# Per-head norm roots on GpSimd as a power, rotation on VectorE, a ternary compare in short pieces, and a new order of work

### What does this kernel compute?

```python
def xattn(h, memory, mask, norm_w, wq, wk, wv, wo, wg):     # 16 heads of 16
    x = rmsnorm(h, norm_w)
    q, k, v = heads(x @ wq.T), heads(memory @ wk.T), heads(memory @ wv.T)
    attn = softmax(where(mask, q k^T * 16**-0.5, -inf))
    return sigmoid(x @ wg.T) * (merge(attn v) @ wo.T)

def ternary_linear(x, w):                                    # groups of 128
    wb = w.astype(bfloat16)
    scale = clip(mean(abs(group(wb))), 1e-8)
    q = clip(round(wb / scale), -1, 1)
    return x @ (wb + (q * scale - wb)).T

def attn(x, w_qkv, w_proj, q_gain):                          # 16 query, 4 key/value heads of 16
    q, k, v = split(ternary_linear(x, w_qkv))
    q, k = rope(rms_norm(q)), rope(rms_norm(k))              # a norm per head
    y = causal_softmax_attention(q * q_gain, k, v)           # 32 x 32
    return ternary_linear(rms_norm(y), w_proj)

def ffn(x, w1, w2, w3):                                      # hidden 704
    # act_quant: to 8 bits by row; weight_quant: clip(round(w / mean|w|), -1, 1) * mean|w|
    h = silu(bitlinear(x, w1)) * bitlinear(x, w3)
    return bitlinear(h, w2)

# x: (64, 32, 256), ctx: (64, 257, 256), mask: (64, 257)
x = x + xattn(layernorm(x), ctx, ~mask, ...)
x = x + attn(layernorm(x), ...)
x = x + ffn(layernorm(x), ...)
```

### What was edited?

The reciprocal root of the 20 per-head mean squares leaves VectorE, where a first guess from the bits and a polynomial made it in ten operations, for GpSimd, which makes it in three, one of them a power of 128x20. The rotation of tile 1 moves from GpSimd to VectorE, so it is there for both tiles. The ternary compare of the weights, before one wide operation with a broadcast threshold for each sign, a difference and a wide product with the scale, becomes ten operations of 128x128 for each sign, which compare and multiply by the scale at once; the thresholds lose their added 2^-9. Of the FFN weights, ScalarE multiplies and rounds (FQ) and VectorE takes off the constant and clips (FR), where VectorE did the first two operations and ScalarE the last. The two ternary weights are laid out as one array and loaded in one transfer. All lists of steps and the assignment of PSUM banks are new; the number of WARM steps is the same.

```diff
...
+        ("B_comb", 0, 1), ("FS",), ("B_wo", 0), ("S", 5, 0), ("S", 5, 1), ("S", 5, 2), ("S", 5, 3), ("B_xT", 0),
+        ("FR", 2), ("DEN", 4), ("FR", 1), ("B_qkv", 0), ("B_rope", 0), ("D_scale", 0), ("S", 6, 0), ("S", 6, 1),
+        ("S", 6, 2), ("S", 6, 3), ("D_kT", 0), ("PT", 5, 1), ("DEN", 5), ("D_S", 0, 0), ("D_S", 0, 1), ("S", 7, 0),
+        ("D_p4", 0, 0), ("S", 7, 1), ("S", 7, 2), ("D_p4", 0, 1), ("S", 7, 3), ("DEN", 6), ("DEN", 7), ("D_y", 0),
+        ("PT", 7, 1), ("B_e1", 1), ("B_comb", 1, 0), ("B_comb", 1, 1), ("D_yT", 0), ("B_wo", 1), ("D_pj", 0),
+        ("B_xT", 1), ("C_xq", 0), ("B_qkv", 1), ("B_rope", 1), ("D_scale", 1), ("C_kap", 0), ("D_kT", 1), ("FR", 0),
+        ("D_S", 1, 0), ("D_S", 1, 1), ("D_p4", 1, 0), ("D_p4", 1, 1), ("C_z", 0, 0), ("C_z", 0, 1), ("C_h", 0, 0),
+        ("D_y", 1), ("C_m", 0, 0), ("C_h", 0, 1), ("C_z", 0, 2), ("D_yT", 1), ("C_m", 0, 1), ("C_h", 0, 2),
+        ("D_pj", 1), ("C_m", 0, 2), ("C_xq", 1), ("C_q", 0), ("C_kap", 1), ("C_z", 1, 0), ("C_z", 1, 1),
+        ("C_h", 1, 0), ("C_z", 1, 2), ("C_m", 1, 0), ("C_h", 1, 1), ("C_h", 1, 2), ("C_m", 1, 1), ("C_m", 1, 2),
         ("C_q", 1), ("C_y", 0), ("C_y", 1),
...
     "pool": [
+        ("Q_root", 0), ("MB", 0), ("QBD", 0), ("MB", 1), ("CL", 2), ("QBD", 1), ("QBD", 2), ("CL", 3), ("Q_root", 1),
+        ("MB", 2), ("MB", 3), ("consts",), ("MB", 4), ("QBD", 3), ("MB", 5), ("CL", 5), ("SPR", 0), ("CL", 4),
+        ("CL", 6), ("QBD", 4), ("SPR", 1), ("QBD", 5), ("SPR", 2), ("QBD", 6), ("SPR", 3), ("CL", 7), ("B_root", 0),
+        ("MB", 6), ("SPR", 4), ("gain",), ("QBD", 7), ("B_qkroot", 0), ("MB", 7), ("SPR", 5), ("SPR", 6), ("SPR", 7),
+        ("D_yroot", 0), ("B_root", 1), ("C_root", 0), ("B_qkroot", 1), ("D_yroot", 1), ("C_root", 1),
     ],
     "sp": [
-        ("x", 0), ("head",), ("ctx", 0), ("wv",), ("mask",), ("ctx", 1), ("ctx", 2), ("ctx", 3), ("tq",), ("tp",),
-        ("x", 1), ("wg",), ("tab",), ("ctx", 4), ("ctx", 5), ("ctx", 7), ("f", 0), ("f", 1), ("f", 2), ("wo",),
-        ("ctx", 6), ("store", 0), ("store", 1),
+        ("head",), ("x", 0), ("wv",), ("ctx", 0), ("ctx", 1), ("mask",), ("ctx", 2), ("ctx", 3), ("x", 1), ("tab",),
+        ("wg",), ("t",), ("ctx", 7), ("wo",), ("ctx", 5), ("ctx", 4), ("f", 1), ("ctx", 6), ("f", 2), ("f", 0),
+        ("store", 0), ("store", 1),
     ],
...
-                elif k == "tq":
-                    load(traw[:, 0:3, :], w_qkv.rearrange("(j p) d -> p j d", p=P), L_t)
-                elif k == "tp":
-                    load(traw[:, 3:5, :], w_proj.rearrange("(j p) d -> p j d", p=P), L_t)
+                elif k == "t":
+                    load(traw[:, :, :], w_tern, L_t)
...
-                elif k == "B_rope":
-                    rope(pool, g_, t)
+                elif k == "B_qkroot":
+
+                    pool.wait_ge(B_ss, n)
+                    g_.tensor_scalar(rt_v[:, :], ss[t][:, :], 1.0 / HD, RMS_EPS_B, ALU.mult, ALU.add).then_inc(B_nr, 1)
+                    pool.wait_ge(B_nr, 2 * t + 1)
+                    g_.tensor_tensor(rt_y[:, :], rt_v[:, :], halfneg[:, :].to_broadcast([P, NQK]), ALU.pow).then_inc(B_nr, 1)
+                    pool.wait_ge(B_nr, 2 * n)
+                    if t == 0:
+                        pool.wait_ge(W_gain, 1)
+                        pool.wait_ge(W_set, 3)
+                    g_.tensor_tensor(srg[t][:, :], rt_y[:, :], gainq[:, :], ALU.mult).then_inc(B_srg, 1)
...
                 elif k == "FQ":
                     j = step[1]
-                    act.wait_ge(F_rnd[j], 2)
-                    sc.activation((w13T[0], w13T[1], w2T)[j][:, :, :].rearrange("p k d -> p (k d)"), fraw[j][:, :],
-                                  ACT.Copy, bias=-MAGIC).then_inc(F_q, 1)
+                    act.wait_ge(F_inv, 2)
+                    act.wait_ge(F_abs, j + 1)
+                    sc.activation(fraw[j][:, :], fraw[j][:, :], ACT.Copy, scale=finv[:, j:j + 1], bias=MAGIC
+                                  ).then_inc(F_rnd[j], 1)
...
-                    v.tensor_scalar(tthr[:, :], tscale[:, :], 0.5 + 2.0 ** -9, None, ALU.mult).then_inc(T_dve, 1)
-                    v.tensor_scalar(tthn[:, :], tscale[:, :], -(0.5 + 2.0 ** -9), None, ALU.mult).then_inc(T_dve, 1)
-                elif part == 1:
-                    dve.wait_ge(T_dve, 4)
-                    v.tensor_tensor(g10(tq1), g10(twb), col(tthr), ALU.is_gt).then_inc(T_dve, 1)
-                    v.tensor_tensor(g10(tq2), g10(twb), col(tthn), ALU.is_lt).then_inc(T_dve, 1)
-                elif part == 2:
-                    dve.wait_ge(T_dve, 6)
-                    v.tensor_tensor(tq1[:, :, :], tq1[:, :, :], tq2[:, :, :], ALU.subtract).then_inc(T_dve, 1)
+                    v.tensor_scalar(tthr[:, :], tscale[:, :], 0.5, None, ALU.mult).then_inc(T_dve, 1)
+                    v.tensor_scalar(tthn[:, :], tscale[:, :], -0.5, None, ALU.mult).then_inc(T_dve, 1)
+                    v.tensor_scalar(tsc[:, :], tscale[:, :], 1.0, None, ALU.mult).then_inc(T_dve, 1)
+                elif part in (1, 2):
+                    thr, over, dst = ((tthr, ALU.is_gt, tq1), (tthn, ALU.is_lt, tq2))[part - 1]
+                    dve.wait_ge(T_dve, 5)
+                    for g in range(10):
+                        last = v.tensor_scalar(g10(dst)[:, g, :], g10(twb)[:, g, :], thr[:, g:g + 1], tsc[:, g:g + 1], over,
+                                               ALU.mult)
+                    last.then_inc(T_dve, 1)
+                else:
                     dve.wait_ge(T_dve, 7)
-                    v.tensor_tensor(g10(tq1), g10(tq1), col(tscale), ALU.mult).then_inc(T_dve, 1)
-                else:
+                    v.tensor_tensor(tq1[:, :, :], tq1[:, :, :], twb[:, :, :], ALU.subtract).then_inc(T_dve, 1)
                     dve.wait_ge(T_dve, 8)
-                    v.tensor_tensor(td[:, :, :], tq1[:, :, :], twb[:, :, :], ALU.subtract).then_inc(T_dve, 1)
+                    v.tensor_tensor(td[:, :, :], tq1[:, :, :], tq2[:, :, :], ALU.subtract).then_inc(T_dve, 1)
                     dve.wait_ge(T_dve, 9)
                     v.tensor_tensor(tw[:, :, :], twb[:, :, :], td[:, :, :], ALU.add).then_inc(T_dve, 1)
...
                 elif k == "FR":
 
                     j = step[1]
-                    fr = fraw[j][:, :]
-                    dve.wait_ge(F_inv, 2)
-                    dve.wait_ge(F_abs, j + 1)
-                    v.tensor_scalar(fr, fr, finv[:, j:j + 1], 1.0, ALU.mult, ALU.min).then_inc(F_rnd[j], 1)
+                    q = (w13T[0], w13T[1], w2T)[j][:, :, :].rearrange("p k d -> p (k d)")
                     dve.wait_ge(F_rnd[j], 1)
-                    v.tensor_scalar(fr, fr, -1.0, MAGIC, ALU.max, ALU.add).then_inc(F_rnd[j], 1)
+                    v.tensor_scalar(q, fraw[j][:, :], MAGIC, 1.0, ALU.subtract, ALU.min).then_inc(F_q[j], 1)
+                    dve.wait_ge(F_q[j], 1)
+                    v.tensor_scalar(q, q, -1.0, None, ALU.max).then_inc(F_q[j], 1)
...
-                elif k == "B_qkroot":
-
-
-                    dve.wait_ge(B_ss, n)
-                    v.tensor_scalar(rt_v[:, :], ss[t][:, :], 1.0 / HD, RMS_EPS_B, ALU.mult, ALU.add).then_inc(B_nr, 1)
-                    dve.wait_ge(B_nr, 9 * t + 1)
-                    v.tensor_scalar(rt_y[:, :].bitcast(I32), rt_v[:, :].bitcast(I32), -0.5, ROOT_BITS, ALU.mult, ALU.add
-                                    ).then_inc(B_nr, 1)
-                    dve.wait_ge(B_nr, 9 * t + 2)
-                    v.tensor_tensor(rt_a[:, :], rt_y[:, :], rt_y[:, :], ALU.mult).then_inc(B_nr, 1)
-                    dve.wait_ge(B_nr, 9 * t + 3)
-                    v.tensor_tensor(rt_b[:, :], rt_a[:, :], rt_v[:, :], ALU.mult).then_inc(B_nr, 1)
-                    dve.wait_ge(B_nr, 9 * t + 4)
-                    v.tensor_scalar(rt_e[:, :], rt_b[:, :], 1.0, None, ALU.subtract).then_inc(B_nr, 1)
-                    dve.wait_ge(B_nr, 9 * t + 5)
-                    v.scalar_tensor_tensor(out=rt_p[:, :], in0=rt_e[:, :], scalar=R[0], in1=rt_e[:, :], op0=ALU.add, op1=ALU.mult
-                                           ).then_inc(B_nr, 1)
-                    for c in (1, 2):
-                        dve.wait_ge(B_nr, 9 * t + 5 + c)
-                        v.scalar_tensor_tensor(out=rt_p[:, :], in0=rt_p[:, :], scalar=R[c], in1=rt_e[:, :], op0=ALU.add,
-                                               op1=ALU.mult).then_inc(B_nr, 1)
-                    dve.wait_ge(W_gain, 1)
-                    dve.wait_ge(W_set, 3)
-                    v.tensor_tensor(rt_a[:, :], rt_y[:, :], gainq[:, :], ALU.mult).then_inc(B_nr, 1)
-                    dve.wait_ge(B_nr, 9 * t + 9)
-                    v.scalar_tensor_tensor(out=srg[t][:, :], in0=rt_p[:, :], scalar=R[3], in1=rt_a[:, :], op0=ALU.add,
-                                           op1=ALU.mult).then_inc(B_srg, 1)
                 elif k == "D_scale":
-                    dve.wait_ge(B_rc if t else B_srg, n)
-                    dve.wait_ge(B_srg if t else B_rc, n)
```

(73 more changed lines are left out.)

### What does the profiler show before the change?

How to read it: one execution, slowest core, us unless ns; L and a number is a source line. 1 busy time by engine, 2 the same in 40 slices (tenths; PEclk the granted TensorE clock), 3 DMA queues, 4 the chain that set the end, 5 groups by cost and what they waited for, 6 DMA issues and landing times.

```text
span 108.3 us, 2908 instructions; the slowest of 8 cores (105.5 to 108.3 us)
## 1 busy us (share of the span) xinstructions
PE 95.5 (88%) x1069; PEld 76.1 (70%) x1069; DVE 80.6 (74%) x260; ACT 66.8 (62%) x170; POOL 44.7 (41%) x77
## 2 busy tenths in 40 slices
PE   5966999999974988997989999997994979999990
PEld 4756989697663755765858897784792867889770
DVE  0414445899999995597999997759997898999710
ACT  3306588999999399329999989361482148064400
POOL 3222179999980998839204230203770002400000
PEclk9995799999999999999999999999999999999999
DMA  2969995999300000000000000000000000000020
GB/s 50 288 163 298 293 309 199 391 240 256 103 0 3 0 0 6 3 0 6 0 0 0 6 0 3 6 0 0 6 0 0 0 3 6 0 0 0 3 94 9
DMA packets 3999, 7.43 MB, mean 69 GB/s; under 512 B 400, under 2 KB 1808, under 8 KB 3984
## 3 DMA queue, kind: packets, MB, share of 16 engines
q1 hardware_dynamic: 3696, 6.71, 21.4%
q10 hardware_dynamic: 288, 0.52, 1.7%
HBM read 6.97 MB, written 0.26 MB: 67 GB/s over the span
## 4 chain that ended last, share of the span: by engine, by line
PE 50%; POOL 19%; DVE 10%; issue 7%; DMA 6%; ACT 3%; SPq 1%; DVEq 0%; POOLq 0%
PE x_ps L1081 12%; PE o_ps L1379 11%; DMA cx<-in_ctx 6%; POOL cTl L412 5%; POOL mbias L465 5%; PE x_ps L1204 3%; PE x_ps L1308 3%; PE o_ps L1222 2%; PE x_ps L1196 2%; PE x_ps L1295 2%; POOL spread L507 2%; POOL spread L504 2%; POOL qbd L490 2%; PE x_ps L1242 2%; PE x_ps L1388 1%
## 5 line engine op out<-in xcount | busy, mean ns | idle before, releaser
L1379 PE MATMUL o_ps<-blank 128*128 128x256 bf16 x160 | 20.6, 273 | 0.0
L1379 PEld LDWEIGHTS o_ps<-blank 128*128 128x128 bf16 x160 | 15.1, 98 | 2.0 <-issue 0.2
L599 ACT ACTIVATE pr<-pr,nb 128x257 f32<-128x257 f32 x32 | 16.1, 506 | 0.2
L779 DVE CUSTOM_DVE_ANT_0 pr<-x_ps,mbias 128x257 f32<-128x257 f32 x32 | 12.2, 417 | 3.1 <-PE x_ps L1196 3.0
L465 POOL TENSOR_SCALAR mbias<-mask 128x257 f32<-128x257 uint8 x8 | 10.0, 1247 | 4.6 <-DMA mask<-in_mask_BxS_bk 4.0
L1204 PE MATMUL x_ps<-head,pr 128*128 128x128 f32 x64 | 9.3, 278 | 1.5 <-DVE nb L779 1.4
L1204 PEld LDWEIGHTS x_ps<-head,pr 128*128 128x128 f32 x64 | 7.1, 141 | 3.4 <-ACT pr L599 2.9
L412 POOL TENSOR_TENSOR cTl<-cx,cTh 128x512 fp32r<-128x512 f32 x6 | 8.6, 1444 | 1.2 <-ACT cTh L525 1.1
L1081 PE MATMUL x_ps<-cTh,wkTh 128*128 128x512 f32 (+1 forms) x20 | 6.5, 412 | 2.1 <-ACT cTh L525 2.1
L525 ACT ACTIVATE kk<-x_ps 128x512 f32<-128x512 f32 (+2 forms) x11 | 5.4, 488 | 4.1 <-PE x_ps L1081 4.0
L507 POOL TENSOR_TENSOR spread<-rst,tab 128x128 f32<-128x128 f32 x8 | 3.8, 480 | 9.5 <-DVE dmax L799 5.4
(11 more groups left out here) (203 smaller groups left out, 236.8 us busy)
## 6 DMA issues: line engine op xcount, KB each, us to landing
cx<-in_ctx SPq DMA_DIRECT2D x8, 256.0 KB, 8.9
fraw<-in_L_ffn_w SPq DMA_DIRECT2D x2, 704.0 KB, 5.4
fraw<-in_L_ffn_w SPq DMA_DIRECT2D x1, 768.0 KB, 8.6
traw<-in_L_attn_w_qkv SPq DMA_DIRECT2D x1, 384.0 KB, 8.6
mask<-in_mask_BxS_bk SPq DMA_DIRECT2D x1, 257.0 KB, 7.4
xq<-in_x SPq DMA_DIRECT2D x2, 128.0 KB, 6.3
fraw<-in_L_xattn_wk ACTq DMA_DIRECT2D x1, 256.0 KB, 3.3
wqT<-in_L_xattn_wq ACTq DMA_DIRECT2D x1, 256.0 KB, 6.3
```

Source lines behind the costliest of these rows:

```text
L599: sc.activation(pr[:, g % P_RING, r, :], pr[:, g % P_RING, r, :], ACT.Exp, bias=nb[:, g, r:r + 1], scale=-1.0, accum_out=st[:, g, r:r + 1] ...
L779: v.tensor_tensor_reduce(out=pr[:, g % P_RING, r, :], in0=xb(f"S{g}", r)[:, 0:LK], in1=mbias[:, g % M_RING, :], scale=1.0, scalar=0.1 * NE ...
L1379: mm(o_ps[:, 0:D], blank[:, 0:P], blank[:, :], start=True, stop=True)
```

### What were the times without the change?

| what | before |
|---|---|
| time, median of 3 (lowest to highest) | 109.27 us (107.92 to 109.51) |
| the profiled execution: its time; span of the slowest core | 110.12 us; 108.3 us |
| busy: PE, DVE, ACT, POOL | 95.5, 80.6, 66.8, 44.7 us |
| of PE's: filler matmuls, line 1379 | 20.6 us |
| chain that ended last: PE, POOL, DVE, issue, DMA | 50%, 19%, 10%, 7%, 6% |
| granted TensorE clock, mean of each core | 0.984 |

### Faster or slower?

Slower: a run takes 7.3% more time than it did.

The changed kernel takes 116.5 us (115.87 to 117.20, five runs), against 109.27 us before: a ratio of 1.073 with a 95% interval of 1.064 to 1.082. The forecast of 107.2 us lay on the wrong side, and its range ended at 110.4. Times are medians of all runs, while ratios leave out runs in which one half of the chip was over 1% longer than the other at a lower granted clock; here that is two of the five, 116.5 (the profiled one) and 115.87 us, which lie no higher than the other three (116.29 to 117.20).

What follows compares the result with a forecast made beforehand. TensorE was taken as nearly saturated up to about 70 us, then the chain as VectorE's short second-tile operations. Savings 1.2 - 0.4 + 1.0 + 0.3 = 2.1 us turn 109.27 into 107.2 us, range 104.8 to 110.4.

Steps and rivals of the forecast that it cites:

- The guess of 1.5 us for the power of 128x20: Second tile's root on GpSimd: power 1.5 us plus 0.7 for neighbours and waits, 2.2 us against 3.2 on VectorE.
- 1.0 us was to be saved: Second tile, root to scaling: 2.2 us on GpSimd, while VectorE rotates, against 3.2 before; 1.0 us saved.
- the first tile's root saves 0.3 us: First tile: the root leaves a stretch bound by TensorE, counted as 0.3 us saved.
- The forecast of 2 to 4 us less VectorE work in the ternary compare: Two-scalar 128x128 operations without separate scale product save VectorE 2 to 4 us; TensorE uses only its idle, so 1.2 us.
- The moved FFN rounding: FFN rounding shifts work between engines off the path: 0 us.
- The clamp that was moved into tile 1: Clamp of the first FFN weight, now ahead of the second tile's softmax: mostly fits a wait.
- The load order: Value weights are loaded ahead of the first context: 0.4 us given back.
- The way to the other side: Power grows with elements to 11 us, some 8 outlasting the old root: about 115 us; slower by over 2%: 0.22.

### Why was the prediction wrong?

**The main cause.** A reciprocal root of 20 columns as a power on GpSimd takes 3.7 us, in both tiles, on the chain. VectorE, which runs its list in order, stands 3.2 us for it each time, and TensorE stands behind VectorE for 2.5 us in tile 0 and 3.4 in tile 1. Behind these waits TensorE then runs at 1.2 GHz for several microseconds: in tile 1 on all eight cores, in tile 0 on five of them, the four slowest among these. With the power taken of one of its 20 columns only (a constant stands in for the other 19 roots) and the order of work left as it was, the kernel took 107.27 us in place of 116.5: 9.2 us, more than the whole loss of 7.2.

**The guess of 1.5 us for the power of 128x20: the step that failed first.** It measured 3.75 us in tile 0 and 3.72 in tile 1. One column takes 0.56 us, so each further column costs, on average, about (3.74 - 0.56) / 19 = 0.17 us. From the sum of squares to the scaling, tile 1 took 5.1 us in place of 3.7, where 1.0 us was to be saved. The Trainium skill's "GPSIMD Engine Reference", in its section on performance against the Vector engine, describes an element-wise operation there as a software loop bounded by the number of elements. This trace agrees that the time grows with the columns: 0.56 us at one and 3.7 us at twenty.

**The forecast that the first tile's root saves 0.3 us, since it leaves a TensorE-bound stretch.** The stretch was TensorE-bound only while VectorE kept reading scores. The new order puts the next sequence's four score reads behind the scaling, hence behind the power, and TensorE idled 2.52 us. Tile 0's softmax began 4.6 us later, 1.2 of it before the root even started. In the old order, where one of these reads stands ahead of the scaling, the same power in tile 0 cost VectorE a wait of 0.30 us. With the root alone changed and the old order kept, the kernel took 113.16 us, a loss of 4.0 us and not 7.2.

**The clock was missing from the sum.** On the slowest core the granted clock was 0.50 from 62 to 66 us, behind the 2.52 us wait, and 0.57 on average from 88 to 92 us, behind the 3.37 us wait; before the change it was 1.00 in both places. The eight score products of tile 0 took 2.07 us there and 1.16 us before. The Trainium skill's "TensorE: Matmul & The Clock Gate", section on the HAM clock gate, says that the array's clock has two levels, full when busy and half when idle. The trace agrees: the granted clock was 1.00 before the waits and 0.50 behind them. Filler matmuls put into the two waits, with the power untouched, brought 116.5 down to 111.62 us, so 4.9 of the 7.2 us were lost through the clock. The other 2.3 us are a balance. At the full clock in both tiles, the long power still cost 111.62 - 107.27 = 4.4 us against the one-column power, and all the rest of the change, with the power so shortened, gave back about 1.9, from 109.2 to 107.27 us.

**The forecast of 2 to 4 us less VectorE work in the ternary compare, of which 1.2 us count.** There was no less: its operations took 4.73 + 2.31 us for the twenty short ones and 2.7 for the three wide ones behind them, 9.7 us in all; before, 9.2 us. The change alone, on the kernel before, took 110.21 us against 109.2, a ratio of 1.006 (1.001 to 1.010). A short operation costs 0.23 us at best, and the first ten, beside which GpSimd was splitting contexts, twice that.

**The moved FFN rounding, counted as nothing.** Two weights are now clipped ahead of tile 0's sum of squares where one was multiplied and rounded; they take 1.06 + 0.64 + 0.86 + 0.61 = 3.2 us where 1.9 us stood before, and the sum of squares is 1.2 us later. What this costs in the kernel's time was not tried apart. The clamp that was moved into tile 1 did fit a wait, as forecast: VectorE still stood 1.79 us behind it for TensorE's products, which ran partly at the slow clock.

**The load order, counted as a loss of 0.4 us.** Nothing shows it; at 48 us the two kernels are level. It was not tried apart.

**The way to the other side** had been named: the power's time growing with its elements, to 11 us, and the kernel at about 115 us. That it grows was right, and so was the last tile's chain as a place where it shows. The size was not: 3.7 us and not 11, but in both tiles and with the clock on top. That 115 lies near the measured 116.5 is luck, since two errors cancel.

**What stays open.** With the root back on VectorE as the polynomial, in the new order, the kernel took 112.82 us, 3.6 above the kernel before. TensorE then still waited 1.65 us in tile 0 and 1.8 us in tile 1; 14 fillers in tile 0's wait gave back 1.2 us. The cores end between 106.7 and 109.9 us, and the four slowest are those with a slow stretch in tile 0 or tile 1. The new order by itself is not the loss, for with the power of one column it took 107.27 us. Which of its parts gains against the kernel before, when the root is short, was not separated. That 107.27 us is also what had been forecast for the whole change is chance: its largest single term, the ternary compare, gained nothing when it was tried alone.

### What carries over to other kernels?

Before an operation is moved to another engine, time it at its real width: here the power took 0.56 us at one column and 3.7 us at twenty. Where two engines hand work back and forth, look in the in-order queue behind the wait for what other engines need, and put that ahead of it. Count a wait of TensorE with what follows it: here the slow clock behind two waits cost 4.9 us, more than the 4.4 us that the long power cost at the full clock.

### What did the runs show of the hardware?

- GpSimd's power: 0.55 to 0.57 us for 128x1 in the changed kernel, and 0.66 and 0.69 us where one column was cut out of the twenty; 3.71 to 3.78 us for 128x20, in both tiles and in all three kernels read that have it.
- The slow clock does not come behind a given wait every time. In one execution of the changed kernel five of the eight cores had it behind tile 0's wait and three, whose waits were as long, had not. In one execution of the kernel with the root back on VectorE, two cores had it in tile 0, two others in tile 1 and four in neither, with spans of 109.7 and 109.9, 109.0 and 108.8, and 106.7 to 107.8 us.
- Short operations of 128x128 bf16 with two scalars per partition followed each other every 0.23 us on VectorE with GpSimd idle. Beside GpSimd's splits ten of them took 4.73 us, the longest 1.30 us, about one split's 1.28. That the one holds up the other was not tried apart.
